# A two-layer decoder on one core: input-only work in a pass of its own, then four lanes in place of two

**Trace summary.** The page is one execution under the profiler, slowest core; times in us unless marked ns, Lnnn a source line. Parts: engine busy times, 40 slices in busy tenths (PEclk is TensorE's granted clock), DMA queues, the critical chain, the costliest instruction groups (busy, mean ns, idle before and its releaser), DMA issues.

```text
span 1772.1 us, 35749 instructions
## 1 busy us (share of the span) xinstructions
PE 1328.7 (75%) x14566; PEld 1008.5 (57%) x14566; DVE 1261.0 (71%) x2529; ACT 656.5 (37%) x1533; POOL 213.0 (12%) x375
## 2 busy tenths in 40 slices
PE   3786778677867886788678768876876656549996
PEld 2574557465646664566457645765665544426664
DVE  5776787679767877787778777967896759643332
ACT  3233523343334333424342443234333433223442
POOL 1010001000100010001000100010001014533333
PEclk9796689678957786878688868876898669869998
DMA  9920000000000000000000000000000036223332
GB/s 315 334 68 1 5 17 2 0 13 8 2 1 19 3 1 1 19 2 1 1 19 2 1 1 19 2 1 1 8 2 1 4 139 209 85 69 59 58 61 40
DMA packets 51216, 70.48 MB, mean 40 GB/s; under 512 B 4912, under 2 KB 46576, under 8 KB 49520
## 3 DMA queue, kind: packets, MB, share of 16 engines
q1 hardware_dynamic: 43904, 58.83, 10.4%
q0 software_dynamic: 7152, 9.38, 3.2%
HBM read 34.52 MB, written 33.67 MB: 38 GB/s over the span
## 4 chain that ended last, share of the span: by engine, by line
PE 42%; DVE 38%; ACT 12%; issue 4%; DMA 2%; POOL 1%; SPq 0%; DVEq 0%; POOLq 0%
PE ps L944 21%; PE ps L948 12%; ACT big L1305 8%; PE ps L1046 5%; DVE ptf L1563 4%; DVE st L1642 3%; ACT ptf L1311 1%; DVE big L1557 1%; DVE ptf L1516 1%; DVE big L1517 1%; DVE st L1554 1%; DMA out<-ptf 1%; DVE xT L1581 1%; PE ps L969 1%; DVE bst L1452 1%
## 5 line engine op out<-in xcount | busy, mean ns | idle before, releaser
L1046 PE MATMUL ps<-ident,big 128*128 128x128 f32 x1024 | 197.7, 357 | 99.2 <-DVE big L1557 54.3
L1305 ACT ACTIVATE big<-ps,st 128x128 f32<-128x128 f32 x768 | 206.2, 402 | 135.1 <-DVE st L1644 135.1
L1046 PEld LDWEIGHTS ps<-ident,big 128*128 128x128 f32 x1024 | 161.0, 186 | 133.0 <-ACT big L1305 73.3
L1563 DVE TENSOR_TENSOR ptf<-ps,ptf 128x1024 f16<-128x1024 f32 x128 | 154.3, 1218 | 53.1 <-ACT ptf L1311 52.1
L1311 ACT ACTIVATE ptf<-ps 128x1024 f16<-128x1024 f32 x128 | 133.4, 1048 | 126.4 <-PE ps L1046 126.4
L1385 POOL TENSOR_TENSOR rstd<-mv,eps 128x1 f32<-128x1 f32 x80 | 17.5, 219 | 1213.7 <-DVE mv L1454 1213.7
L1642 DVE TENSOR_REDUCE st<-ps 128x8 f32<-128x1024 f32 x96 | 117.0, 1219 | 32.2 <-PE ps L944 31.7
L944 PE MATMUL ps<-wo,qhl 128*128 128x256 f32 x512 | 117.2, 385 | 0.6
L944 PEld LDWEIGHTS ps<-wo,qhl 128*128 128x128 f32 x512 | 95.7, 191 | 15.5 <-issue 1.9
L944 PE MATMUL ps<-experts,ptf 128*128 x312 | 100.8, 385 | 0.0
L948 PE MATMUL ps<-xT_h,wq_h 128*128 128x128 f16 x512 | 95.8, 228 | 0.0
(11 more groups left out here) (341 smaller groups left out, 3406.9 us busy)
## 6 DMA issues: line engine op xcount, KB each, us to landing
scratch<-blank SPq DMA_DIRECT2D x10, 1950.0 KB, 18.2
big<-in_gu SPq DMA_DIRECT2D x8, 1024.0 KB, 5.4
ptf<-scratch SPq DMA_DIRECT2D x39, 130.0 KB, 2.1
kf<-in_dn SPq DMA_DIRECT2D x8, 512.0 KB, 6.3
xin<-in_x SPq DMA_DIRECT2D x16, 128.0 KB, 2.1
cin<-in_ctx SPq DMA_DIRECT2D x16, 128.0 KB, 2.2
big<-in_wq SPq DMA_DIRECT2D x2, 1024.0 KB, 8.5
wo<-in_wo SPq DMA_DIRECT2D x1, 2048.0 KB, 13.7
```

Source lines behind the costliest of these rows:

```text
L1046: m = pe.transpose(ps_f(u, j // 4, P, (j % 4) * P), big[u][:, j * P:(j + 1) * P], ident[:])
L1305: m = f(big[u][:, c], ps_all[u][:, c], ACT.Exp, scale=scale, bias=st32[u][:, 3, j:j + 1])
L1563: S(u, tt(pt_l[u][:, c], ps_all[u][:, c], pt_h[u][:, c], ALU.subtract), f"pt{n}l{h}")
```

**Old kernel.**

- median of 3 runs: 1772.84 us (1771.69 to 1775.52)
- span of the profiled execution: 1772.1 us, 35749 instructions
- busy: PE, DVE, ACT, POOL: 1328.7 (75%), 1261.0 (71%), 656.5 (37%), 213.0 (12%) us
- chain that ended last, by engine: PE 42%, DVE 38%, ACT 12%, issue 4%, DMA 2%
- clearing of the scratch tensor: 10 transfers of 1950 KB, 18.2 us median to landing
- DMA over the span: 70.48 MB

**Reference program.**

```python
x = x + L0_attn(ln(x))        # 32 heads, 8 kv heads, rotary, window 32, sinks
x = x + L0_xattn(ln(x), ctx)  # 16 heads of 16 on ctx, rms norm on q and k
x = x + L0_ffn(ln(x))         # 64-way router, top 8, expert biases
x = x + L1_attn(ln(x))        # 32 query heads of 8, 8 kv heads, plus a memory
x = x + L1_xattn(ln(x), ctx)  # scores summed over the batch (all 16 sequences)
x = x + L1_ffn(ln(x))         # 8 experts, top 2

# in L0_attn:  only x, no earlier result
q = (x @ Wq + bq); k = (x @ Wk + bk); v = (x @ Wv + bv)
q = q * cos + rotate_half(q) * sin;   k = k * cos + rotate_half(k) * sin
# in L0_xattn: only ctx
k = rms_norm(ctx @ k_w.T + k_b, norm_k_w);   v = ctx @ v_w.T + v_b
# in L1_xattn: only ctx
K = ctx_h @ Wh;  V = ctx_h @ Wh
```

**Modification.** The program now has three parts. A front takes four sequences at a time through norm, projections, rotation, splitting into high and low halves, context keys and values, and stores all of it in DRAM (`q_kept`, `k_kept`, ...). Then every engine waits for `front_done`. The middle has four lanes of two PSUM banks; each lane loads its sequence's stored tensors and runs the dependent stages, four times over, in fully unrolled orders written out as tables (`TENSOR_ORDER`, `SCALAR_ORDER`, `POOL_ORDER`, `VECTOR_ORDER`, `SYNC_ORDER`). Where a half of a softmax had banks of its own beside the other half's, both now share the lane's two banks in turn. Some copies out of PSUM go from DVE to ACT (`xTn`, `a12`, `a16`, the second copy of `a5`), and the multiplication by the reciprocal sums (`normed0`) and two bias additions go from DVE to POOL. The last part loads x and the mixed values back from DRAM and is otherwise as before. The clearing of scratch is issued from lane 3's first context load.

```diff
-TURNS = NSEQ // 2
-TENSOR_TURN = """
-1:T01 1:a50 0:tr1 1:a51 0:a7 1:a52 1:a53 0:pkk 1:a60 0:pk1 0:c10 0:c11 1:a61 0:T10 0:T11 1:kv1 0:pv1 0:pv1z
...
+LANES, GROUPS = 4, NSEQ // 4
+TURNS = NSEQ // LANES
+TENSOR_ORDER = """
+0:S0a 1:S0a 2:S0a 0:S0b 1:S0b 3:S0a 2:S0b 0:T00 0:T01 1:T00 0:W0a 1:T01 0:W0b 2:T00 0:P0 1:W0a 3:S0b 1:W0b 0:tr1 2:T01 1:P0
...
+SYNC_ORDER = """
+0:q 1:q 0:x 2:q 0:v 1:x 0:c 3:q 1:v 2:x 1:c 2:v 3:x 2:c 3:v 3:c 0:kT 0:q 1:kT 1:q 2:kT 2:q 3:kT 3:q 0:v 1:v 0:sx 0:sn 0:x
...
-        PS = [ctx.enter_context(nc.psum_tensor(f"ps{u}", [P, 4, 512], F32)) for u in range(2)]
+        PS = [ctx.enter_context(nc.psum_tensor(f"ps{u}", [P, 2, 512], F32)) for u in range(LANES)]
...
+            def f_pair(g, j):
...
+                for a in range(2):
+                    o = PS[n % 2][:, a, :]
+                    w_h, w_l, c, cb = (wk_h, wk_l, (2 * a + j) * P, 2048) if j < 2 else (wq_h, wq_l, (8 * a + j - 2) * P, 0)
+                    mm(o, b0[:, cb + c:cb + c + P], ones[:], True, False)
+                    for k in range(KT_):
+                        m = mm3(o, w_h[:, k, c:c + P], w_l[:, k, c:c + P], fT_h[g % 2][:, k, :], fT_l[g % 2][:, k, :],
+                                False, k == KT_ - 1)
...
+            for g in range(GROUPS):
+                f_pair(g, 0)
+                if g == 0:
+                    pe.wait_ge(sig("wc_in"), 5 * 16)
+                f_context(g)
+                f_pair(g, 1)
+                f_values(g, 0)
+                f_pair(g, 2)
+                f_kv(g, 0)
...
+            def f_rotate(g, j):
...
+                t, p = turned_q[n % 2], PS[n % 2][:, :, :].rearrange("p a (s t) -> p (a s) t", s=4)
+                for i, table in enumerate((cosT, sinT)):
+                    m = tt(t[:, i].rearrange("p a s t -> p (a s) t"), p, table[:, None, :].to_broadcast([P, 8, T]), ALU.mult)
+                m.then_inc(sig("f_rot"), 1)
...
+            def f_turn(g, j):
...
+                pool.tensor_tensor(o[:, :, 0, :], t[:, 0, 0], t[:, 1, 1], ALU.subtract)
+                pool.tensor_tensor(o[:, :, 1, :], t[:, 0, 1], t[:, 1, 0], ALU.add).then_inc(sig("f_comb"), 1)
...
+            def load_c(u):
+                before(u, "mixs")
+                move(cT[u][:], c_kept[seq(u), :, 0], f"in{u}")
+                move(vp1[u][:], vp_kept[seq(u)], f"in{u}")
+                if seq(u) == LANES - 1:
+                    clear()
+
+            def load_kT(u):
+                sp.wait_ge(sig("pv0", u), at("pv0", turn[u], u))
+                move(kp[u], kT_kept[seq(u)], f"in{u}")
...
             def scores1(u, half):
 
                 if half == 0:
-                    W("qkT1", u)
                     W("qT1", u)
-                for j in range(8 * half, 8 * half + 8):
-                    h = head_at(j, 2)
+                    pe.wait_ge(sig(f"in{u}"), 128 * (turn[u] + 1))
+                else:
+                    W("e10", u)
+                for j in range(8):
+                    h = head_at(8 * half + j, 2)
...
-                    m = mm(ps_f(u, j // 4, P, (j % 4) * P), pt_h[u][r, c], pt_l[u][r, c], True, True)
-                m.then_inc(sig(f"s1p{half}", u), 1)
+                    m = mm(ps_f(u, j // 4, P, (j % 4) * P), pt_h[u][r, c], kp[u][r, c], True, True)
+                S(u, m, f"s1p{half}")
```

More of the change, by code:

```diff
@@ L116 @@
-"""
[L119 to L148, removed]
+TENSOR_ORDER = """
@@ new lines, with in_order @@
+2:v 0:c 1:sx 1:sn 1:x 1:c 3:v 0:kT 2:sx 2:sn 2:x 0:q 2:c 3:sx 1:kT 3:sn 3:x 1:q 3:c 2:kT 2:q 3:kT 3:q 0:v 1:v 0:sx 0:sn 0:x
+2:v 0:c 1:sx 1:sn 1:x 1:c 3:v 0:kT 2:sx 2:sn 2:x 2:c 3:sx 1:kT 3:sn 3:x 3:c 2:kT 3:kT 0:sx 0:sn 1:sx 1:sn 2:sx 2:sn 3:sx
+3:sn
+"""
+def in_order(order, stages, turn):
+    times = {}
+    for item in order.split():
+        u, name = int(item[0]), item[2:]
+        turn[u] = times.get((u, name), 0)
+        times[u, name] = turn[u] + 1
+        stages[name](u)
+    assert times == {(u, name): TURNS for u in range(LANES) for name in stages}, times
@@ L166, in sig, with each @@
             return sigs[name]
-        def two(name, shape, dt=F32):
-            return [sb(f"{name}{u}", shape, dt) for u in range(2)]
-        PS = [ctx.enter_context(nc.psum_tensor(f"ps{u}", [P, 4, 512], F32)) for u in range(2)]
+        def each(make, name, shape, dt=F32, lanes=range(LANES)):
+            return [make(f"{name}{u}", shape, dt) for u in lanes]
+        PS = [ctx.enter_context(nc.psum_tensor(f"ps{u}", [P, 2, 512], F32)) for u in range(LANES)]
         ident = sb("ident", [P, P])
         identb, identm = sb("identb", [P, P], H16), sb("identm", [P, P], BF16)
+        mask = sb("mask", [P, NBLK * 64], BF16)
+        sinkT = sb("sinkT", [P, 32])
         eps = sb("eps", [P, 4])
@@ L193, in program @@
         vall = sb("vall", [P, NSEQ, 2, P])
[L196 to L202, removed]
+        xlow = sb("xlow", [P, DM])
+        kf = each(sb, "kf", [P, 2, 512], F32, range(2))
@@ new lines, in lane_buffers @@
+        def lane_buffers(make, lanes):
+            shapes = {"xr": [P, DM], "xn": [P, DM], "bst": [P, 6], "mv": [P, 2], "rstd": [P, 6], "xT": [P, KT_, T],
+                      "cT": [P, DM], "big": [P, 2048], "ptf": [P, 2048], "st32": [P, 4, 32], "af": [P, DM],
+                      "aT": [P, KT_, T], "sm": [P, 16]}
+            return {name: each(make, name, shape, F32, lanes) for name, shape in shapes.items()}
+        lane = lane_buffers(sb, range(2))
+        tri, route = sb("tri", [P, 2 * P], H16), sb("route", [P, 16 + NB + NE * NE])
@@ L601, in vector_b @@
             own.link(stt(mixf, accf, -1.0, accf, ALU.mult, ALU.max))
[L602 removed]
+            ts(mixf, mixf, 1.0, None, ALU.max).then_inc(sig("mix_ready"), 1)
+            for u in range(LANES):
+                dve.wait_ge(sig("kept", u), 32 * TURNS)
             own = Own(dve, "dve_own_b")
@@ new lines, in _ @@
+            for k in range(KT_):
+                move(qst[k][:].rearrange("p l s a n -> p (l s a n)")[:, 0:4096].bitcast(F32), A["wq"][:, k, :], "wq_in")
+            for i in (KB, VB, NK_):
+                move(rows[:, i, :], A["rows"][i:i + 1, :].to_broadcast([P, DM]), "wc_in")
+            move(wkv[:], A["wkv"], "wc_in")
+            move(whf[:], A["wh"], "wc_in")
+            rows_of_group(1)
+            move(xn[0][:], A["mask"], "later")
+            move(sinkT[:], A["sinkT"], "later")
@@ new lines, in _, with before @@
+            for name, n in (("f_stored", 1), ("f_k", 2 * GROUPS), ("f_q0", 4 * GROUPS), ("f_q1", 4 * GROUPS),
+                            ("f_v_st", GROUPS), ("f_c_st", GROUPS), ("f_vp_st", GROUPS), ("f_kt_st", GROUPS)):
+                sp.wait_ge(sig(name), 16 * n)
+            sp.wait_ge(sig("later"), 16 * 19)
+            sp.sem_inc(sig("front_done"), 1)
+            turn = [None] * LANES
+            def before(u, name):
+                if turn[u]:
+                    sp.wait_ge(sig(name, u), at(name, turn[u] - 1, u))
@@ new lines, in seq, with load_q, load_v @@
+            def seq(u):
+                return turn[u] * LANES + u
+            def load_q(u):
+                before(u, "wo0")
+                move(qhl[u].bitcast(H16), q_kept[seq(u)].rearrange("p l a h n -> p (l a h n)"), f"q_in{u}")
+                for lo in range(2):
+                    move(khl[u][:, lo, :, 32:160], k_kept[seq(u), :, lo], f"q_in{u}")
+            def load_v(u):
+                before(u, "s3bp1")
+                for i2 in range(2):
+                    base = v_kept[seq(u)]
+                    for ip in range(2):
+                        b = (2 * ip + i2) * WIN
+                        move(vhl[u][64 * i2:64 * i2 + 64, :, 512 * ip:512 * ip + 512], base[b:b + 64], f"in{u}")
+                if seq(u) == 0:
+                    weights()
@@ new lines, in clear @@
+            def clear():
+                sp.dma_start(out[NSEQ], blank[:, 0:DM]).then_inc(sig("stored"), 16)
+                rows_of = scratch.rearrange("(c p) d -> p c d", p=P)
+                nothing = blank[:, None, :].to_broadcast([P, 15, RW])
+                for i in range(SLOTS // (15 * P)):
+                    sp.dma_start(rows_of[:, 15 * i:15 * i + 15, :], nothing).then_inc(sig("cleared"), 16)
+            in_order(SYNC_ORDER, {"kT": load_kT, "q": load_q, "x": load_x, "v": load_v, "c": load_c, "sx": store_x,
+                                  "sn": store_n}, turn)
@@ new lines, in f_values @@
+            def f_values(g, j):
+                if j == 1:
+                    pe.wait_ge(sig("f_vl"), 2 * g + 1)
+                for i in range(2):
+                    s = slice((2 * j + i) * P, (2 * j + i + 1) * P)
+                    mm(ps_f(2, i), ones[:, 0:P], b0[:, 2560:3072], True, False)
+                    for k in range(KT_):
+                        m = mm3(ps_f(2, i), fT_h[g % 2][:, k, s], fT_l[g % 2][:, k, s], wv_h[:, k, :], wv_l[:, k, :],
+                                False, k == KT_ - 1)
+                m.then_inc(sig("f_v"), 1)
@@ new lines, in f_columns, with f_products @@
```

(188 more changed lines are left out.)

1256 lines of the change are left out of this document (651 added, 605 removed), and 10 rows, old and new, of the table DONE.

**Forecast.** It took VectorE to bound the four-lane loop at 85 to 90% busy. Loading 25, front 240, last stores 10, loop with filling and draining 727, clearing 25 and last part 340 sum to 1367 us, range 1290 to 1450.

**Outcome.** Change in run time: -5.1%.

The changed kernel takes 1684.95 us (1680.49 to 1686.54, four runs) against 1773.61 for the kernel before beside it: ratio 0.9492, 95% interval 0.9475 to 0.9509. It is 5.1% faster. I had predicted 1367 us, so the direction is right and nearly four fifths of the forecast gain is missing.

What follows compares the result with a forecast made beforehand.

Steps and rivals of the forecast that it cites:

- the 178 forecast: Four-lane loop: four sequences, one per lane, take 178 us with VectorE 85 to 90% busy; 712 us in all.
- 125 us of TensorE per four sequences: Loop: moving projections, rotations, splits and context work out removes about 125 us of TensorE, leaving about 133 per four sequences.
- VectorE now bounds: Four-lane loop: VectorE, with 145 to 160 us per four sequences against TensorE's 133, sets the pace.
- VectorE's term: Four-lane loop: VectorE's work left per four sequences, 145 to 160 us after about 110 leave.
- four lanes fill the fullest engine to 85 or 90%: Four-lane loop: with chains of some 130 us per sequence, four lanes keep VectorE 85 to 90% busy.
- the rival for slower: Loop: fixed orders make four lanes wait as two did, 332 us per four sequences, about 1970 us total; slower 0.02.
- A lane's chain of operations: Four-lane loop: one sequence's dependent operations add up to some 130 us, so four lanes can nearly fill VectorE.
- the four groups: Front: each group of four sequences takes 60 us with waits, 52 of it TensorE at full clock; 240 in all.
- the loading: Start of the front: loading weights takes 25 us before the groups.
- the last stores and first loads: End of the front, at the barrier: 10 us put for the last stores.
- The clearing ahead of the key loads: After the barrier: 19.5 MB of clearing queued before the first key load costs the lanes 25 us.

**Why the prediction was wrong.**

Right: the direction, and the idea behind it (input-only work four sequences wide, four lanes to cover the waits). The last part came close (340 us forecast, 347 measured). Wrong: the size, by 318 us: 253 of them in the loop (752 us forecast with filling, draining and the clearing, 1005 measured), 58 in the front and the barrier (275 forecast, 333 measured), 7 in the last part. A turn, below, is the time in which the loop does four sequences, one per lane.

**The main cause of the measured time is that a turn takes 242 us instead of the 178 forecast, because TensorE kept 196 us of work per turn where the forecast left it 133, and because neither it nor VectorE is filled as far as was assumed.** Two steps led there.

The first is a sum over rows that overlap. I added up the busy time of the groups of matmuls that leave the loop and got 125 us of TensorE per four sequences. Each row counts a matmul from its start to its modelled end, 0.22 us, but in the kernel before they start 0.06 us apart:

```profile
737.47 0.23 PE L948 MATMUL ps<-xT_h,wq_h 128*128 128x128 f16 x1
737.53 0.22 PE L948 MATMUL ps<-xT_h,wq_l 128*128 128x128 f16 x1
737.59 0.22 PE L948 MATMUL ps<-xT_l,wq_h 128*128 128x128 f16 x1
737.65 0.22 PE L948 MATMUL ps<-xT_h,wq_h 128*128 128x128 f16 x1
```

The three query groups alternate, so each of them is busy for nearly the whole of the same 17 us, and I took that three times (3 times 16.8 us is 50). Counted from start to start over four whole sequences, all the groups that leave are about 68 us, not 125. Four sequences also took 348.6 us before and not 332, with 267 us of TensorE and not 258. 267 less 68 is 199; TensorE's work in a turn was measured at 195.65 us. That is more than the whole turn that I forecast, so the statement that VectorE now bounds fell with it. The Trainium skill, "TensorE: Matmul & The Clock Gate", section "Step-by-step: what each phase is for", says that the drain of one matmul overlaps the fill of the next, so that the distance between two is shorter than the latency of one; the trace agrees, with 0.22 us long and 0.06 us apart. VectorE's term was too small as well, 145 to 160 us forecast and 173 measured, mostly by the same 332 for 348.6 (its work before was 270 us, not 252).

The second is the assumption that four lanes fill the fullest engine to 85 or 90%. In the changed kernel TensorE is busy 81% of a turn and VectorE 71%, where both had 77 and 78% in the kernel before. As an estimate: 196 us of TensorE at 85 to 90% would be a turn of 217 to 230 us, so the first step accounts for some 40 to 50 of the 64 us by which the turn was missed, and the second for the rest. Neither engine is full: with 15.4 us of TensorE's work taken from a turn it became 7.6 us shorter, with 29.3 us of VectorE's 9.4, with 23.9 us of ScalarE's 4.6.

The fixed order in which each engine takes the lanes has a part in it: with other order tables and all work the same, the turn went from 241.8 to 218.5 us, and with the scratch clearing moved into the front as well the kernel took 1586.39 us, 0.893 of the kernel before. But the order did not act as less idling of TensorE, which was idle 46 us per turn with the old tables and 45 with the new. 22 of the 23 us are its busy time, 195.6 to 173.2 us for the same matmuls, at a granted clock of 0.75 and of 0.84 of the full 2.4 GHz, that is, with less of the turn at the lower level, 1.2 GHz. The forecast had no term for the clock.

What the four lanes do bring was of the forecast's kind: when every engine takes the lanes in pairs, with the rest of the change kept, a turn takes 314.5 us and the kernel 1985.13 us, 12% slower than before. As the rival for slower I had named four lanes that wait as the two did, 332 us per four sequences and 1970 us. It did not occur; the kernel in pairs shows that without lanes to cover the waits its total is about right, though by other terms: the turn is 18 us shorter than the 332, the front and the barrier 58 us longer than forecast. A lane's chain of operations, put at some 130 us, was not measured by itself; in pairs, two lanes took 157 us.

The front and the barrier took 58 us more than forecast. Some 44 of them are the four groups, 284 us where I had put 240: three took 65 to 69 us and the first 81, where 60 were forecast. Neither TensorE nor the rotation's chain is full there: with the low-part products of its projections left out, 53 us less of TensorE's busy time, the front became 19 us shorter, and with one of the two combining operations left out, 51 us less of GpSimd, 16. About 6 us are the loading (the first rotation started at 30.7 us, where I had put 25), and about 9 are the last stores and first loads (19 us between the last rotation and the first masks, where I had put 10). The clearing ahead of the key loads, put at 25 us, cost the first turn 13; the kernel with the clearing in the front took 1674.72 us, 10 less. What I had not put at all is the clock behind the barrier: TensorE stands still for 28.9 us and then works at the lower level until 390 us, for 57 us of the first turn.

Not tried: the kernel before with better tables or with an earlier clearing, so how much of its 348.6 us per four sequences is order is open. So is what bounds the turn of 218.5 us, in which TensorE and VectorE are each busy 79%, and why the clock was higher in it.

**What to carry to other kernels.**

Count a pipelined engine's work from start to start, or by the union over the stretch, before subtracting it: the busy times of interleaved groups of matmuls add up to two or three times what they occupy. When work is cut from engines with fixed orders and none of them is full, at least half of it may not come back: here a fifth to a half did. Make the tables from the durations of the kernel's own trace, and look for bulk transfers that stand in the queue ahead of what the new order wants first: here the new order without moving the clearing earned 37 us, with it 99. Read the gain afterwards by engine, too: here it was TensorE's clock that rose, while its idle time stayed.

**What was not expected of the hardware.**

TensorE's busy time is no constant of the work. The same middle part kept it busy 210.54 us per turn at a granted clock of 0.68 (two lanes at a time), 195.65 at 0.74 (the changed kernel) and 173.10 at 0.84 (other tables); busy time times clock is 143, 145 and 145 us, so the work at the full clock is, as an estimate, 145 us in all three and the rest is the clock. At the barrier the price of a pause can be read: 28.9 us without work, then 57 us of work at the lower level. Within a turn the clock does not follow the total of the idle time: that was 46 us per turn at 0.75 and 45 at 0.84. In the front, the clock went down from 0.92 to 0.79 together with the work that was left out of its projections. Taking work from VectorE or ScalarE alone also shortened TensorE's busy time, from 195.65 to 191.18 and 189.30 us, at clocks of 0.76 and 0.78.

GpSimd needed 1.92 us for a product of 128x1024 fp32 elements in SBUF (the second operand repeated along the columns) where VectorE had needed 1.22. The Trainium skill, "GPSIMD Engine Reference", section "3.1 Elementwise — side-by-side cycle accounting", gives a ratio of 1.96 for an addition of 2048 elements; here it was 1.6. Beside such a product VectorE is slowed: its cast of 128x512 elements from fp32 to fp16 in SBUF took 2.01 us where it ran together with one, and 0.43 us with the product on VectorE.
